# The fourth node update of a gated graph network, moved from the node pass into the four graph steps

## The diff under test

The node pass runs three updates per pair and group in place of four, in a new order, and stores the state after the third, turned, in a new array `f3_of_nodes_turned`. It also keeps the row sums of x from its first loop in `xsum`. The fourth update, the addition of x, the centering and the three stores stand in the graph steps: step 0 takes 25 groups, then 24, 25 and 24. A group begins in an even chunk and ends in the odd one behind it. Every 128x128 matmul with block diagonal weights in the steps becomes two of 64x64: `straight` for the gates, `crossed` for the transforms, whose input comes with its halves exchanged, since the gather writes to `j ^ 1`. On VectorE's side the lines shown stand around the update, the scan and the three choices, which keep their order; ScalarE gets five more operations of 128x512 for each group. The addition of x is done by TensorE, with the identity, into the same bank as the turned rows.

```diff
+def straight(pe, out, weights, rows, start, stop):
+    for at in (slice(0, D), slice(D, P)):
+        mm = pe.matmul(out[at], lhsT=weights[at, at], rhs=rows[at], start=start, stop=stop)
+    return mm
+
+def crossed(pe, out, weights, rows):
+    for at, to in ((slice(0, D), slice(D, P)), (slice(D, P), slice(0, D))):
+        mm = pe.matmul(out[to], lhsT=weights[at, at], rhs=rows[at], start=True, stop=True)
+    return mm
...
+ORDER = ((0, 0), (0, 1), (2, 0), (2, 1), (1, 0), (1, 1))
...
-                for q in range(8):
+                for q in range(6):
...
+GROUPS_OF = ((0, 25), (25, 24), (49, 25), (74, 24))
...
+    def begun(j):
+        return j // 2 if j % 2 == 0 and j // 2 < groups else None
+    def ending(j):
+        return begun(j - 1) if j >= 1 else None
...
                     turn(pe, p_t, g[:, q]...).then_inc(s_t, 1)
-                if live(j - 1, C):
-                    pe.matmul(p_r[:], lhsT=m.wT[:, HR, :], rhs=f, start=True, stop=False)
-                    pe.matmul(p_n[:], lhsT=m.wT[:, HN, :], rhs=f, start=True, stop=True)
+                if old is not None:
+                    pe.wait_ge(s_nf4, old + 1)
+                    pe.wait_ge(s_npre, old + 1)
...
+                    rows_and_x(p_n, nf4, m.center, old).then_inc(s_np, 1)
                 if live(j, C):
                     pe.wait_ge(s_gt, j + 1)
...
-                    pe.matmul(p_m[h][:], lhsT=m.wT[:, WK, :], rhs=gT[:, h], ...)
+                    crossed(pe, p_m[h], m.wT[:, WK], gT[:, h]).then_inc(s_w, 1)
+                if new is not None:
+                    straight(pe, p_r, m.wT[:, HR], nf[:, new % 2], True, True).then_inc(s_ng, 1)
                     transform(j, h, 1)
+                if new is not None:
+                    straight(pe, p_n, m.wT[:, HN], nf[:, new % 2], True, True).then_inc(s_ng, 1)
+                if old is not None:
+                    pe.wait_ge(s_nf4b, old + 1)
+                    rows_and_x(p_r, nf4b, m.ident, old).then_inc(s_np, 1)
...
+                if new is not None:
+                    pe.wait_ge(s_nr, new + 1)
+                    straight(pe, p_r, m.wT[:, HZ], nf[:, new % 2], True, True).then_inc(s_ng, 1)
+                straight(pe, p_z, m.wT[:, HZ], f, True, False)
                 transform(j, h, 2)
...
+                straight(pe, p_n, m.wT[:, HN], f, True, True)
...
+                straight(pe, p_r, m.wT[:, HR], f, True, False)
                 pe.wait_ge(s_scan, 4 * j)
+                straight(pe, p_r, m.wT[:, IR], agg, False, True).then_inc(s_gates, 1)
...
+            def rows_and_x(to, f, by, k):
+                pe.matmul(to[:], lhsT=m.ident[:], rhs=nx[:, k % 2], start=True, stop=False)
+                for b in range(4):
+                    mm = pe.matmul(to[:, b * P:(b + 1) * P], lhsT=f[:, b * P:(b + 1) * P], rhs=by[:], start=False, stop=b == 3)
+                return mm
...
+                if old is not None:
+                    nc.vector.tensor_tensor(ndif[:], ndif[:], nzg[:], ALU.mult).then_inc(s_ndif, 1)
+                    nc.vector.tensor_tensor(nf4[:], ndif[:], ncand[:], ALU.add).then_inc(s_nf4, 1)
                 if live(j - 2, C):
                     update(j - 2, h)
+                if old is not None:
+                    nc.vector.scalar_tensor_tensor(out=ncen..., in0=bc(m.xsum[:, first_group + old], 2, [P, 8, D]), ...)
+                if new is not None:
+                    nc.vector.scalar_tensor_tensor(out=npre[:], in0=p_n[:], scalar=m.bias[:, B_HN:B_HN + 1], in1=nrg[:], ...)
...
+                if new is not None:
+                    nc.vector.tensor_tensor(ndif[:], nf[:, new % 2], ncand[:], ALU.subtract).then_inc(s_ndif, 1)
```

More of the change, by code:

```diff
@@ L520, in loop_twice, with pair_of, number, item @@
         turned(j, j < SUMMED)
-FIRST, SECOND = range(2)
-def slot(k):
-    return k % 2, k // 4, k // 2 % 2
+ORDER = ((0, 0), (0, 1), (2, 0), (2, 1), (1, 0), (1, 1))
+def pair_of(j, t):
+    return j - 2 if t == 2 else j - 1
+def number(j, t):
+    if is_below(j, 2):
+        return t
+    if is_last(j, NI + 2):
+        return 3 * j - 4
+    return 3 * j - 4 + (0, 2, 1)[t]
+def item(j, q, back):
+    return (j, q - back) if q >= back else (j - 1, q - back + 6)
+def is_live(at):
+    return live(pair_of(at[0], ORDER[at[1]][0]), NI)
+def one_before(at):
+    for back in range(1, 12):
+        prev = item(*at, back) if back <= 6 else item(at[0] - 1, at[1], back - 6)
+        if is_live(prev):
+            return prev
+    return None
 def nodes_and_sum(nc, m):
@@ L568, in nodes_and_sum @@
         p_r, p_z = ps("p_r"), ps("p_z")
-        p_n = [ps(f"p_n{stage}") for stage in range(2)]
+        p_n = [ps(f"p_n{u}") for u in range(2)]
         p_in, p_out = ps("p_in"), ps("p_out")
@@ L578, in nodes_and_sum @@
         s_sq0 = sem("x_squared")
+        s_xsum = sem("x_sum_kept")
         s_var0 = sem("x_variance")
@@ L720, in body @@
                         load_sum(b, b)
-                store_rows(two, FIRST, 1, 1)
+                store_rows((j - 1, 3))
                 if summing:
@@ L724, in body @@
                     store_f0_rows(window(j, -1), 1)
+                store_rows((j - 1, 4))
+                if summing:
                     store_x1(window(j, 0), 0)
-                store_rows(one, FIRST, 0, 0)
-                store_rows(two, SECOND, 0, 0)
+                store_rows((j - 1, 5))
                 if summing:
                     store_f0_turned(window(j, -1), 1)
[L730 to L746, removed]
+                store_rows((j, 0))
+                store_rows((j, 1))
                 if summing:
                     store_f0_rows(window(j, 0), 0)
-                store_rows(two, SECOND, 0, 1)
+                store_f3(j, 0)
+                store_rows((j, 2))
                 if summing:
                     store_x1(window(j, 1), 1)
-                store_rows(one, FIRST, 1, 0)
+                store_f3(j, 1)
                 if live(j + 1, NI):
@@ L760, in _ @@
             for u in range(2):
-                sp.wait_ge(s_ros[FIRST][u], 32 * NI)
-                sp.wait_ge(s_ros[SECOND][u], 16 * NI)
+                for t in range(3):
+                    sp.wait_ge(s_ros[t][u], 16 * NI)
+                sp.wait_ge(s_f3s[u], 16 * NI)
             for k in range(2):
@@ L840, in _, with free, gates @@
         def _(pe):
[L841 to L845, removed]
+            def free(s, prev):
+                if prev is not None:
+                    t, u = ORDER[prev[1]]
+                    pe.wait_ge(s[u], number(prev[0], t) + 1)
+            def gates(at):
+                j, (t, u) = at[0], ORDER[at[1]]
+                n = number(j, t)
+                if t == 0:
+                    pe.wait_ge(s_f0, 2 * (j - 1) + u + 1)
@@ L868, in gates @@
[L868 to L874, removed]
@@ new lines, in gates @@
+                elif t == 1:
+                    pe.wait_ge(s_f[u], number(j, 0) + 1)
+                    f = fT[:, 0, u]
+                else:
+                    pe.wait_ge(s_f[u], number(j - 1, 1) + 1)
+                    f = fT[:, 1, u]
+                prev = one_before(at)
+                free(s_r, prev)
+                pe.matmul(p_r[:], lhsT=m.wT[:, HR, :], rhs=f, start=True, stop=True).then_inc(s_gr[u], 1)
+                if not is_below(n, 1):
+                    pe.wait_ge(s_pre[u], n)
@@ new lines, in gates, with turn_out @@
+                pe.matmul(p_n[u][:], lhsT=m.wT[:, HN, :], rhs=f, start=True, stop=True).then_inc(s_gn[u], 1)
+                free(s_z, prev)
+                pe.matmul(p_z[:], lhsT=m.wT[:, HZ, :], rhs=f, start=True, stop=True).then_inc(s_gz[u], 1)
+            def turn_out(at):
+                j, (t, u) = at[0], ORDER[at[1]]
+                pe.wait_ge(s_f[u], number(j, t) + 1)
+                free(s_ro, one_before(at))
+                settle(pe, s_tick)
+                turn(pe, p_out, fT[:, t, u], m.ident[:]).then_inc(s_to[u], 1)
@@ new lines, in uses @@
+            def uses(j, summing):
+                out = []
+                for q in range(6):
+                    if summing and q in (0, 2) and live(window(j, q // 2 - 2), C):
+                        out.append((q, s_fc, window(j, q // 2 - 2) + 1))
+                    if summing and q in (1, 4) and live(window(j, q // 4), C):
+                        out.append((q, s_x1, window(j, q // 4) + 1))
+                    if q in (3, 5) and live(j, NI):
+                        out.append((q, s_f0, 2 * j + q // 5 + 1))
+                return out
@@ L906, in turn_in, with taken @@
+            def taken(j, q, summing):
+                here = [(s, n) for k, s, n in uses(j, summing) if k < q]
+                if not here:
+                    if is_below(j, 1):
+                        return
+                    before = TURN <= j - 1 < SUMMED if isinstance(j, int) else summing
+                    here = [(s, n) for k, s, n in uses(j - 1, before)]
+                if here:
+                    pe.wait_ge(*here[-1])
```

(140 more changed lines are left out.)

403 lines of the change are left out of this document (187 added, 216 removed).

## The computation

```python
h = relu(layernorm(x))                       # after layer 0
def gru(a, feat):
    gi = a @ w_ih.T + b_ih;  gh = feat @ w_hh.T + b_hh
    r = sigmoid(i_r + h_r);  z = sigmoid(i_z + h_z)
    n = tanh(i_n + r * h_n)
    return (1 - z) * n + z * feat
for _ in range(4):                           # layer 1
    msgs = (einsum('nd,khd->knh', feat, W) + b)[etypes, src]
    feat = gru(segment_sum(msgs, dst), feat)
x = x + feat
h = relu(layernorm(x))                       # read by layers 2 and 3
```

## Where the time went without the edit

| what | value |
|---|---|
| median of three runs | 5771.38 us |
| the profiled execution, its own time | 5775.32 us |
| its span in the trace | 5773.5 us |
| node pass, first and last start of a new state | 372.8 to 1978.4 us |
| four graph steps, first and last start of r's sigmoid | 2006.9 to 4161.0 us |
| TensorE matmul, busy share of the span | 71% |
| VectorE | 69% |
| ScalarE | 46% |
| GpSimd | 71% |

### One profiled run, no edit

The page is one execution under the profiler, slowest core; times in us unless marked ns, Lnnn a source line. Parts: engine busy times, 40 slices in busy tenths (PEclk is TensorE's granted clock), DMA queues, the critical chain, the costliest instruction groups (busy, mean ns, idle before and its releaser), DMA issues. The chain is left out here.

```text
span 5773.5 us, 60888 instructions
## 1 busy us (share of the span) xinstructions
PE 4122.0 (71%) x13293; PEld 2040.4 (35%) x13293; DVE 4012.2 (69%) x6524; ACT 2646.9 (46%) x4710; POOL 4101.5 (71%) x3995
## 2 busy tenths in 40 slices
PE   0049999888888799978997998899889951114541
PEld 0024454444444344434443444344344420001110
DVE  7779999888888777757775777677655555555431
ACT  2357777666666555545554555455433322220000
POOL 6767777776773477767776776777577757774777
PEclk9999999999999899999998999999999975555565
DMA  7854445666665444434443444455456643232321
GB/s 224 286 191 160 158 163 183 203 188 198 202 197 182 151 134 133 131 105 126 129 130 105 129 130 124 127 155 154 136 143 161 157 114 80 77 80 72 90 87 46
DMA packets 710172, 828.64 MB, mean 144 GB/s; under 512 B 166274, under 2 KB 366407, under 8 KB 709949
## 3 DMA queue, kind: packets, MB, share of 16 engines
q1 hardware_dynamic: 578013, 699.37, 37.5%
q0 software_dynamic: 129872, 125.48, 11.9%
q10 hardware_dynamic: 2064, 1.32, 0.1%
HBM read 417.10 MB, written 412.51 MB: 144 GB/s over the span
## 5 line engine op out<-in xcount | busy, mean ns | idle before, releaser
L439 POOL DMA_INDIRECT g_step<-f_rows,lab_i x1536 | 1585.7, 1032 | 574.7 <-issue 466.9
L1427 PE MATMUL step_p_w<-step_gT,wT 128*128 128x512 f32 x1176 | 607.0, 598 | 6.2 <-ACT step_wb L1466 6.2
L1518 DVE COPY_PREDICATED step_p_m<-step_mask,step_wb 128x512 f32<-128x512 uint8 x588 | 411.6, 700 | 250.3 <-ACT step_wb L1466 243.5
L793 POOL DMA_INDIRECT nd_g<-h_and_label,src_i x392 | 424.2, 1082 | 192.4 <-issue 114.6
L785 POOL DMA_INDIRECT nd_xg<-in_x,dst_i x392 | 451.1, 1151 | 139.2 <-issue 139.2
L812 POOL DMA_INDIRECT h_and_label<-slot,lab_at x392 | 422.1, 1077 | 147.8 <-issue 130.0
L439 POOL DMA_INDIRECT typed_g<-h_rows,lab_i x392 | 383.6, 979 | 153.8 <-issue 119.2
L439 POOL DMA_INDIRECT logits_g<-h_rows,lab_i x392 | 372.0, 949 | 152.1 <-issue 119.2
L2062 POOL DMA_INDIRECT out<-attend_o,last_i x392 | 382.9, 977 | 135.0 <-issue 119.1
L1466 ACT ACTIVATE step_wb<-step_p_w,bias 128x512 f32<-128x512 f32 x588 | 402.0, 684 | 109.7 <-PE step_p_w L1427 105.5
L1008 ACT ACTIVATE nd_zg<-nd_p_z,bias 128x512 f32<-128x512 f32 x392 | 268.3, 684 | 300.8 <-PE nd_p_z L874 297.7
(11 more groups left out here) (304 smaller groups left out, 10089.2 us busy)
## 6 DMA issues: line engine op xcount, KB each, us to landing
f_rows<-nd_ro SPq DMA_DIRECT2D x294, 256.0 KB
step_mask<-masks SPq DMA_DIRECT2D x392, 160.0 KB
h_rows<-nd_cen SPq DMA_DIRECT2D x98, 512.0 KB
step_fT<-f_turned SPq DMA_DIRECT2D x196, 256.0 KB
f_turned<-step_fn SPq DMA_DIRECT2D x147, 256.0 KB, 2.2
f_rows<-step_rows SPq DMA_DIRECT2D x147, 256.0 KB, 3.6
h_and_label<-nd_hx SPq DMA_DIRECT2D x49, 528.0 KB, 4.5
f_rows<-nd_h SPq DMA_DIRECT2D x49, 512.0 KB, 3.1
```

Of the source, the lines that this page charges most:

```text
L439: nc.gpsimd.indirect_dma_start(out=g[:, c % RING, j, :], out_offset=None, in_=table, in_offset=bass.IndirectOffsetOnAxis(ap=idx[:, 8 * c + ...
L793: nc.gpsimd.indirect_dma_start(out=g[:, c % RING, j, :], out_offset=None, in_=m.ht, in_offset=bass.IndirectOffsetOnAxis(ap=m.src_i[:, 8 * ...
L1427: pe.matmul(p_w[:], lhsT=m.wT[:, WK + k, :], rhs=gT[:, h], start=True, stop=True).then_inc(s_w, 1)
L1518: nc.vector.copy_predicated(p_m[h][:], mask[:, h, k + 1], wb[:, k - 1]).then_inc(s_sel, 1)
```

## On the chip

Run time went up by 11.9%.

The changed kernel took 6459.56 us in the median of four runs (6452.75 to 6464.11), the kernel before 5773.88 us beside it: the ratio is 1.1186, with a 95% interval of 1.1167 to 1.1206. That is 686 us more.

A forecast was written before the change was run, and what follows sets the result against it. Gathers were to bound the node pass's second part, and the order of TensorE's and VectorE's queues the graph steps: 5771 - 160 (node pass) + 600 (steps), about 6210 us, range 5960 to 6370.

The forecast's parts named there:

- The main cause: Graph steps, chunk ending a group: TensorE goes on to row sums only after VectorE's fourth update, 1.4 us for two operations.
- The chain's lengths: Graph steps, sum of r to sum of r: 15.5 us for a chunk ending a group, 11.4 for one beginning it.
- The step that failed first: Graph steps: two chunks take 27 against 20.8 us; 98 groups at 6.1 us each add 600 us.
- The step that failed second: Node pass: 584 gathers at 1.30 instead of 1.53 us save 135 us, a shorter tail maybe 25: 160 in all.
- the tail: End of the node pass, before step 0: a shorter one may give 25 us more, an estimate.
- the early pairs: Node pass, ahead of its second part: these pairs run faster but then wait for the gathers, so they were not counted.
- Blocks cost no more than the whole: TensorE in the graph steps: side-by-side blocks overlap and should cost no more than the whole matmul; queues keep their order.
- four matmuls of half the columns: TensorE, evidence that blocks overlap: four such matmuls took 1.97 us together where one lasts 1.09.
- The other side: Graph steps: blocks overlap, new waits hide behind gathers, a chunk stays near 10.6 us, time near 5650; chance of faster 0.18.

## Afterwards

### Why the prediction missed

The way was right, slower, and so was the mechanism in the graph steps; the size was not, and in the node pass the mechanism was wrong as well. 440 us more were forecast and 686 measured, and the range ended at 6370 us, 90 below the result.

**The main cause, as forecast and shown.** In the chunk that ends a group, TensorE's queue stands still until VectorE has made the fourth state, with work behind it that could run. The trace shows 333.7 us of this wait. With the wait alone taken away, by other data and with all work in place, the kernel took 6055.2 us in place of 6459.6: 404 us less, of the 752 us by which the steps had grown. With the first two transforms put ahead of the waiting row sum, nothing else changed, it took 6245.1 us, though TensorE then waited 355.5 us for the copied rows in place of 181.6. The Trainium skill, "TensorE: Matmul & The Clock Gate", section "Part 2: What happens when you issue a matmul", says that matmuls stay in program order. The trace agrees: a transform whose input was ready at 2997.11 us started at 3000.69, behind the row sum.

**The chain's lengths, right at full clock.** The prediction counted 15.5 us for the chunk that ends a group and 11.4 us for the one that begins it, by following the waits from one sum of r to the next. Measured were 15.6 and 11.55 us where the clock stayed up. The rest of the groups' work, behind the wait, cost another 218 us: without any of it the steps fell from 2502.9 to 2284.9 us.

**The step that failed first: 600 us for the steps, measured 752.** The term was 98 groups at 6.1 us each, 27 us for two chunks in place of 20.8. The prediction took every matmul at 0.86 us, the price at the clock of 2.4 GHz. In the changed steps TensorE waits for the copied rows and for the fourth state, and in some of the chunks the granted clock falls: 0.81 in one that took 18.1 us, against 1.00 in one of 15.6. The matmul right behind the wait took 2.08 us in the first of these and 1.12 in the second. From the starts of the sigmoid, two chunks of the first three steps took 28.3 us in the mean in place of 27.15 (the 15.6 and 11.55 together), which over 24 pairs and three steps is 83 us. The fourth step, which centers rows in place of turning them, took 30.5 us for two chunks, 3.3 more than 27.15 and so another 80 us; it was priced like the others. In the run without the groups' work its chunk was 1.2 us longer too: VectorE has one operation more, for which TensorE stood 1.08 us in place of 0.36, and the centering took 1.16 us where a turn took 0.66. The gaps between the steps grew by 19 us. Together that is 182 us, where the miss is 152; most of the rest is that two chunks before took 21.2 us in the mean, and not the 20.8 read at one place of the trace. With the wait taken away, the granted clock was 0.99 over 500 us of the steps (0.91 with it), and in the first three steps nearly every ending chunk took 12.5 us.

**The step that failed second: 160 us saved in the node pass, measured 68.** The prediction held that GpSimd's gathers set the pace of its second part, in which layer 0's messages are summed; it counted 135 us there, 25 at the tail, and nothing for the early pairs. The gathers did not set it. With three slots for a chunk in place of four, TensorE comes to the turns and the centering that need a message sum in the same slot at whose end VectorE makes it; before, they stood at least one slot later. TensorE waited 248 us for these sums, where it had waited 40, its granted clock in one stretch fell from 0.93 to 0.83, and two chunks still took 38.6 us (38.8 before). So the second part gave 6 us and the tail 7; the other 55 came ahead of the first sum, from the early pairs. With the sum moved to the head of its slot, two chunks took 33.4 us and the whole kernel 6329.7 us, 130 less. The node pass then saved 198 us: 131 in the second part, near the 135 forecast, 7 at the tail, and 60 ahead of the first sum.

**Blocks cost no more than the whole: right.** Put into the kernel before, the blocks alone took 5792.3 us against 5779.8, a ratio of 1.0024; its chunks wait for their gathers, so this run alone would show little. In the changed kernel the blocks help: with whole matmuls it took 6679.3 us in place of 6459.6. What the prediction called four matmuls of half the columns, 1.97 us together, are two, each recorded twice; that they overlap holds. The Trainium skill, "TensorEngine Tiling (Array Packing)", section "Tiling Modes", says that tiles load and multiply in parallel and independently. The trace agrees: a straight and a crossed block that read the same half of the partitions started 0.02 us apart, at 3008.42 and 3008.44.

**The other side** was a chunk near 10.6 us, with the new waits hidden behind the gathers. Without the groups' work a chunk took 10.7 us in the median of the first three steps. With it the waits were not hidden: the gathers stood 615.6 us for TensorE's turn.

**What stays open.** Without any of the groups' work the steps were still 131 us longer than before, of which 62 lie in the last step, and blocks alone added about 11 in the kernel before. A wait of 1.86 us for ScalarE's copy, where gate matmuls used to stand, points to the new order of the gates. That was argued from the trace and not tried by itself. How much of the 130 us in the node pass is the wait and how much the granted clock, which rose from 0.83 to 0.88 with it, was not parted either.

### What to carry to other kernels

An engine with spare time by its busy share is not free to take work: what counts is where the new instruction stands in its queue, and what waits behind it. Count from one landmark of the loop to the next through every queue, and put an instruction that waits for a late value behind all that can run without it. A loop with fewer slots has also less time between making a value and reading it; look for each reader that slid into its maker's slot, and add to the price of a wait what TensorE's clock lost behind it, as here.

### What the runs showed that was not expected

The wait on TensorE cost more here than its own length. The wait of 3.4 us in 98 chunks is 334 us, and taking it away gave 404; the granted clock over 500 us of the steps was then 0.99 in place of 0.91. In the node pass it was the other way: there 139 us less of waiting gave 130.

Two 64x64 matmuls into one PSUM bank, one to each half of its partitions, took 1.02 us together (four records, r's sum at 3007.57 in the changed kernel). One whole matmul of a row sum took 1.02 us as well (two records, at 2911.59 in the run with the wait taken away).

Weight loads for a whole matmul behind blocks began 0.81 us after the loads before them (3010.24 in the changed kernel). Loads between blocks began after 0.29 us, so they ran less far ahead where the shape changed. The Trainium skill, "TensorEngine Tiling (Array Packing)", section "Tiling Modes", says that a change of the tiling mode drains TensorE. The trace agrees so far as the loads wait there. A whole matmul at 3002.56 started 0.96 us after the pair of blocks ahead of it, at 3001.60, where the next gate's pair starts 0.85 us behind r's (3007.57 to 3008.42). So a change of shape cost about 0.1 us of TensorE's time here, an estimate from these four starts.
